# Source-logit look-up of a graph attention layer: tile index innermost, 266 instead of 322 edge columns gathered

**Trace summary.** One profiled execution on the slowest core, in us unless ns is written; L12 is line 12 of the kernel. 1 busy time (PEld: TensorE's weight loads), 2 busy tenths in 40 slices (PEclk: granted clock), 3 DMA queues, 4 the chain that ended last, 5 costly groups with the idle time before them and its releaser, 6 DMA issues. The chain is left out here.

```text
span 5218.2 us, 77266 instructions
## 1 busy us (share of the span) xinstructions
PE 4190.0 (80%) x19647; PEld 3363.5 (64%) x19648; DVE 3184.6 (61%) x9410; ACT 1395.8 (27%) x3007; POOL 2510.2 (48%) x2508
## 2 busy tenths in 40 slices
PE   3888898887999699999766601788888788499999
PEld 2667667665777498889645500555555555399898
DVE  5444444445787655555689912666666666756655
ACT  0000000003555355555411100222222222244444
POOL 4777777774444100000068864777777777000000
PEclk8676666667999699999899955776767766699999
DMA  5333333332000100000110001333333333100000
GB/s 173 102 103 103 102 101 103 102 102 66 13 13 13 45 1 1 2 1 1 41 23 3 2 3 38 98 97 97 97 97 97 97 97 96 41 8 8 15 8 15
DMA packets 153533, 290.42 MB, mean 56 GB/s; under 512 B 52495, under 2 KB 94497, under 8 KB 153254
## 3 DMA queue, kind: packets, MB, share of 16 engines
q0 software_dynamic: 96928, 234.96, 16.3%
q1 hardware_dynamic: 56454, 53.54, 3.2%
HBM read 265.05 MB, written 22.64 MB: 55 GB/s over the span
## 5 line engine op out<-in xcount | busy, mean ns | idle before, releaser
L377 POOL DMA_INDIRECT att_rows<-projected,att_picked x880 | 903.0, 1026 | 256.1 <-issue 236.2
L377 POOL DMA_INDIRECT agg_rows<-normed,agg_picked x880 | 852.8, 969 | 256.2 <-issue 236.5
L474 PE MATMUL agg_part<-agg_rows,agg_weighted 128*128 128x256 f32 x1760 | 758.2, 575 | 0.0
L1978 PE MATMUL att_part<-att_rows,att_hot 128*128 128x260 f32 x1760 | 737.7, 561 | 1.6 <-DVE att_rows L1929 1.4
L1207 DVE TENSOR_TENSOR mix_h_lo<-mix_full,mix_h_hi 128x512 fp32r<-128x512 f32 (+1 forms) x560 | 347.2, 624 | 506.1 <-ACT mix_full L1084 504.5
L471 PEld LDWEIGHTS agg_count<-ones_col,agg_hot 128*128 128x128 f32 x1760 | 357.4, 274 | 318.3 <-issue 193.6
L1083 ACT ACTIVATE mix_h_hi<-mix_ps_h,mix_bias 128x512 fp32r<-128x512 f32 (+1 forms) x560 | 356.5, 637 | 651.1 <-PE mix_ps_h L1251 637.4
L442 DVE TENSOR_TENSOR sums<-sums,agg_part 128x256 f32 x440 | 185.2, 421 | 518.4 <-PE agg_part L474 495.3
L474 PEld LDWEIGHTS agg_part<-agg_rows,agg_weighted 128*128 128x128 f32 x1760 | 459.3, 288 | 61.3
L1978 PEld LDWEIGHTS att_part<-att_rows,att_hot 128*128 128x128 f32 x1760 | 436.7, 274 | 67.1 <-DVE att_rows L1929 3.1
L1961 PEld LDWEIGHTS att_ps_logit<-att_table,att_hot_turned 128*128 128x128 f32 x880 | 183.1, 259 | 450.3 <-issue 450.3
(11 more groups left out here) (303 smaller groups left out, 8460.3 us busy)
## 6 DMA issues: line engine op xcount, KB each, us to landing
agg_rows<-normed,agg_picked POOLq DMA_INDIRECT x880, 2.7
att_rows<-projected,att_picked POOLq DMA_INDIRECT x880, 2.8
projected<-attention_sums SPq DMA_DIRECT2D x7, 910.0 KB
nodes<-x SPq DMA_DIRECT2D x7, 896.0 KB, 11.6
normed<-nodes SPq DMA_DIRECT2D x7, 896.0 KB, 5.6
conv_x_in<-x SPq DMA_DIRECT2D x49, 128.0 KB, 2.0
out<-nodes SPq DMA_DIRECT2D x7, 896.0 KB, 4.1
maxima_got<-source_logit,maxima_picked POOLq DMA_INDIRECT x322, 2.3
```

Of the source, the lines that this page charges most:

```text
L377: pool.indirect_dma_start(rows[:, half * U + u, g, :], None, source, bass.IndirectOffsetOnAxis(picked[:, at, u * GE + g:u * GE + g + 1].bi ...
L474: last_mm = pe.matmul(part[u % 2][:, :], weighted[:, u % HOT, g, :], rows[:, u, g, :], start=(g == 0), stop=(g == GE - 1))
L1978: mm = pe.matmul(part[u % 2][:, :], hot[:, u, g, :].bitcast(F32), rows[:, u, g, :], start=(g == 0), stop=(g == GE - 1))
```

**Timings so far.**

- time, median of 3 runs: 5216.43 us (5215.95 to 5224.14)
- span of the profiled execution (the page gives it as its only time): 5218.2 us
- TensorE busy: 4190.0 us, 80%
- VectorE busy: 3184.6 us, 61%
- GpSimd busy: 2510.2 us, 48%
- ScalarE busy: 1395.8 us, 27%
- gathers of this stage (line 1630): 322, first starts at 2629.6 us, last at 3120.6 us
- masks, first and last start (line 1724): 2636.4 and 3009.7 us
- scans of `running` (line 1766) start: 3124.92 us

**Task.**

```python
N_NODES, HEADS = 6250, 4                        # 100000 edges, sorted by dst
h = (x @ W).reshape(N, H, C)
a_src = jnp.einsum('nhc,hc->nh', h, att_src)    # source logits, 4 heads
a_dst = jnp.einsum('nhc,hc->nh', h, att_dst)
e = jax.nn.leaky_relu(a_src[src] + a_dst[dst], negative_slope=0.2)
m = jax.ops.segment_max(e, dst, num_segments=N)
p = jnp.exp(e - m[dst])
...
```

**Modification.** The number of columns in a gathered chunk goes from 23 to 19, so 14 chunks hold 266 columns and the quads take 516 columns, in 129 quads. The logit table, the product in PSUM, the mask's broadcast and the masked product are laid out as (head, tile) instead of (tile, head), so that the sum over tiles reads adjacent floats instead of every fourth. The operations and their sizes are otherwise the same.

```diff
-    CH = 23
+    CH = 19
     NCH = 14
     GATHERED = NCH * CH
...
-        table = st.sbuf("table", [P, NT, H])
+        table = st.sbuf("table", [P, H, NT])
...
-        masked = st.sbuf("masked", [P, 2, QUAD, NT, H])
+        masked = st.sbuf("masked", [P, 2, QUAD, H, NT])
...
                         mm = pe.matmul(out, row_hot_turned[:, 1 - par, q, :],
-                                       table[:, :, :].rearrange("p a h -> p (a h)"), start=True, stop=True)
+                                       table[:, :, :].rearrange("p h a -> p (h a)"), start=True, stop=True)
...
-            dve.tensor_copy(table[:, :, :], a.sums[:, 0:NT, D:W1H]).then_inc(table_ready, 1)
+            dve.tensor_copy(table[:, :, :], a.sums[:, 0:NT, D:W1H].rearrange("p a h -> p h a")).then_inc(table_ready, 1)
...
                             masked[:, par, 2 * h:2 * h + 2, :, :],
-                            ps_rows[par][h][:, 0:2 * NT * H].rearrange("p (q a h) -> p q a h", q=2, a=NT),
-                            column_hot[:, par, 2 * h:2 * h + 2, :, None].to_broadcast([P, 2, NT, H]), ALU.mult)
+                            ps_rows[par][h][:, 0:2 * NT * H].rearrange("p (q h a) -> p q h a", q=2, a=NT),
+                            column_hot[:, par, 2 * h:2 * h + 2, None, :].to_broadcast([P, 2, H, NT]), ALU.mult)
...
                     dve.tensor_reduce(logit[:, ds(k * QUAD + GATHERED, QUAD), :],
-                                      masked[:, par, :, :, :].rearrange("p q a h -> p q h a"), AX, ALU.add
+                                      masked[:, par, :, :, :], AX, ALU.add
                                       ).then_inc(looked_up, 1)
```

**Estimate beforehand.** GpSimd's gathers were taken to end the stage: 266 x 1.25 + 129 x 0.78 = 433 us instead of 492, saving about 59 us with the work behind unchanged. Forecast 5157 us, 8 times in 10 between 5145 and 5173.

**Effect.** New time over old: 0.9765, so faster.

The changed kernel took 5095.54 us (median of 4 runs, 5094.72 to 5096.81) against 5216.71 us before (4 runs). The ratio is 0.9765, with a 95% interval of 0.9751 to 0.9779: 121 us faster, twice the 59 us that were forecast.

What follows compares the result with a forecast made beforehand.

Steps and rivals of the forecast that it cites:

- What bounds the stage: End of the stage before the scans: GpSimd's gathers end last, not VectorE's quads; scans wait 109.8 us for the last chunk.
- The share of the smaller number of gathers: GpSimd's gathers, 266 instead of 322: the last ends near 3063 instead of 3122 us, saving about 59 us.
- The hold as a constant: GpSimd's gathers: VectorE's two comparisons hold one gather per quad by about 0.78 us, 101 us over 129 quads.
- a shifted phase of gathers and comparisons: GpSimd against VectorE's comparisons: can move the 0.78 us hold within 0.7 to 0.87, 10 us either way.
- the old sum, 322 x 1.25 + 115 x 0.78: GpSimd's gathers before the change: free gathers of 1.25 us plus a 0.78 us hold per quad make 492 us.
- The forecast of 433 us for the gathers: GpSimd's gathers after the change: 266 x 1.25 + 129 x 0.78 = 332 + 101 = 433 us.
- the layout only buys room: VectorE's quads: even with the slow sum they end near 3058 us, about when the gathers do; fewer gathers bring the time.
- The sum's own gain: VectorE's sum over tiles: contiguous, 784 elements take about 0.97 instead of 1.56 us, 0.58 less.
- TensorE's floor: Turn, ScalarE's copy and product on TensorE: only 0.42 us a quad to spare, so a quad falls from 3.27 to about 2.85 us.
- The slower side: GpSimd held by the contiguous sum too: about 0.9 us more a quad, 116 us, about 5273 us; chance of slower 0.03.

**Why the prediction was wrong.**

**The main cause of the outcome.** The kernel went from 5216.71 to 5095.54 us because the gathers that GpSimd issues, which end the stage, took 373.1 instead of 492.0 us. About half of this is their number, 266 instead of 322: with that alone the kernel took 5156.4 us. The other half is the shorter sum on VectorE (967 instead of 1555 ns), which brings VectorE's comparisons round sooner and so shortens what they hold GpSimd back per group of four columns (a quad) from 0.70 to 0.25 us: with the layout alone the kernel took 5165.3 us, and with the full change and an extra sum that restored the old period of 3.26 us it took 5157.6 us.

**What bounds the stage: right.** The prediction said that the stage ends with the gathers and not with VectorE's look-ups, since the scans waited 109.8 us for the last chunk. After the change they still wait, 20.0 us.

**The share of the smaller number of gathers: right in size.** 59 us were forecast for it; with it alone the gathers took 61 us less and the kernel was 60 us faster.

**The hold as a constant: this step failed.** The prediction read that one gather per group takes 1.73 instead of 0.94 us, and carried 0.78 us for each of 129 groups, 101 us. It allowed for a shifted phase of gathers and comparisons, but only within 0.7 to 0.87 us, 10 us either way. The measured hold after the change was 373.1 - 266 x 1.249 - 13 x 0.71 = 31.7 us, 0.25 us each. The 0.78 us was no cost of the comparisons but a result of the rhythm: a gather that starts while VectorE compares waits until it is nearly done, two free gathers take 2.50 us, and the period, from one group's comparisons to the next group's, was 3.27 us. With the period at 2.70 the wait is 0.20 us; the rest of the 0.25 is GpSimd's copy of the next offsets, held in the same way at 12 of the 13 changes of chunk (0.69 instead of 0.21 us). Three runs bear this out: the old period restored with the new layout gave gathers of 1.73 us again; a period of 4.07 us, in which three gathers fit, gave held gathers of 1.28 us, and all of them together took 379.4 instead of 431.3 us; and with the comparisons cut to 4 elements each, gathers took 949 ns in the mean. That the old sum, 322 x 1.25 + 115 x 0.78, gave 492 us as measured was no proof of the rule: any rule that is fitted at one period gives the time at that period. It also hid 9 us of chunk changes behind a hold 0.08 us too large. The forecast of 433 us for the gathers and the measured 373.1 differ by these two terms: 69 us less hold, 9 us of chunk changes that the sum left out.

So the claim that the layout only buys room, and the smaller number of gathers the time, was wrong: the layout by itself was worth 51 us, though the sum that it shortens is off the path that ended last.

The Trainium skill, "SBUF — State Buffer", section "Who interferes with whom", says that a VectorE instruction with two SBUF inputs contends with a GpSimd instruction that reads SBUF, while `tensor_reduce` never contends on trn2. The trace agrees: the comparisons have two SBUF inputs and held gathers, the contiguous sums of 0.96 us and the masks, which read PSUM, held none. The section "SBUF: two separate sides" of the same page of the Trainium skill says that whichever of the two starts first has the shared ports for its whole instruction. Here the measurement differs for the gathers: comparisons that began 0.62 us into a gather took their usual 0.69 us, and the gather its usual 0.94.

**The sum's own gain: right.** 0.97 us was forecast from a contiguous sum of 1024 elements, and 0.967 was measured. The Trainium skill, "SBUF — State Buffer", section "Door 1: The DMA port swizzle", tells of 16-byte lines in SBUF, each of which must be hit at least twice for full rate. The old sum read one float of each 16 bytes, and the trace agrees in direction, 1555 against 967 ns for 784 elements.

**TensorE's floor: wrong.** The prediction held the period at 2.85 us, because turning, ScalarE's copy and the product follow one another on TensorE. It came out at 2.69 us with VectorE still never idle. The product's modelled end overlaps the next transposes: it started at 2802.17 and ran 1.59 us, to 2803.76, and they started at 2803.49. With the comparisons cut, VectorE waited 46.5 us for TensorE, and the period, 2.64 us, shows where the floor of that chain lies here. The forecast total did not use the 2.85 us, since the gathers end last. But the period sets the hold: at 2.85 us it would be 0.35 instead of 0.20 us a quad, an estimate from the 2.50 us of two gathers, or some 19 us over 129 quads.

**The slower side.** The forecast of 5273 us, were the contiguous sum to hold GpSimd too, did not occur; no gather waited on a sum in any of the runs. A faster VectorE that lets GpSimd through sooner was not among the cases, and the range of 5145 to 5173 us missed on the fast side.

**What to carry to other kernels.**

When one engine holds another at its start, don't carry the hold seen in one trace over as a cost per event: write down both periods, find at which point of one the other starts, and work the hold out anew for the changed period. Look also for what an engine with 110 us of slack does to the engine that ends the stage; shortening its instructions by 0.58 us gave back 51 us here, though it waited before and after. And split a change of two parts in thought: costed alone, the layout would have had a forecast gain of zero, a claim that one run of it could test.

**What the runs showed of the hardware that was not expected.**

- A gather already under way is not disturbed by comparisons that begin 0.62 us after it, nor are they by it; one that starts 0.07 us after the comparisons waits for their end. The line lies close to the gather's start: the first quad's comparisons began 0.10 us after a gather, which took its usual 0.94 us, while nine gathers that led by 0.01 to 0.04 us, at the period of 4.07 us, took 1.78 to 1.84. One exception is on record: with the old period restored, a gather that led by 0.18 us took 1.96.
- The hold can also end with the first of the two comparisons. Two gathers of the changed kernel, early in the stage, started almost alike after the start of the first comparison (0.36 and 0.39 us) and took 1.14 and 1.38 us; the first was let go about when the second comparison began, the other when the sum did. What decides between the two is open:

```profile
2646.34 0.69 DVE L1733 TENSOR_TENSOR maxima_row_hot<-columns,maxima_node_row 128x512 fp32r<-128x512 f32 x1
2646.70 1.14 POOL L1630 DMA_INDIRECT maxima_got<-source_logit,maxima_picked  x1 [0.31 <-issue]
2646.94 0.36 DVE L1737 TENSOR_TENSOR maxima_column_hot<-columns,maxima_node_column 128x196 f32<-128x196 f32 x1
...
2681.40 0.68 DVE L1733 TENSOR_TENSOR maxima_row_hot<-columns,maxima_node_row 128x512 fp32r<-128x512 f32 x1
2681.79 1.38 POOL L1630 DMA_INDIRECT maxima_got<-source_logit,maxima_picked  x1 [0.31 <-issue]
2682.00 0.35 DVE L1737 TENSOR_TENSOR maxima_column_hot<-columns,maxima_node_column 128x196 f32<-128x196 f32 x1
```

- GpSimd's plain copies are held too: the copy of a new chunk's offsets took 0.69 instead of 0.21 us at 12 of the 13 changes of chunk in the changed kernel, where it started some 0.32 us into the comparisons; with the comparisons cut, its median was 213 ns again.
- The hold is not monotonic in VectorE's work: the 266 gathers took 373.1 us at a period of 2.69 us, 431.3 at 3.26 and 379.4 at 4.07.
- Reading every fourth float made a sum of 784 elements 1.6 times as long (1555 against 967 ns).
